# The second mixture's token lists, written as runs of 128 slots

### What does this kernel compute?

```python
logits = x @ router_w.T                       # 2048 tokens x 32 experts
probs = jax.nn.softmax(logits, axis=-1)
rw, sel = jax.lax.top_k(probs, 8)
rw = rw / jnp.sum(rw, axis=-1, keepdims=True)
for e in range(32):                           # a scan in the original
    w_e = jnp.sum(jnp.where(sel == e, rw, 0), axis=-1)
    h = jax.nn.silu(x @ wg[e]) * (x @ wu[e])  # inner width 192
    acc = acc + h @ wd[e] * w_e[:, None]
x = x + acc                                   # x normed ahead of the mixture
```

### What was edited?

For each token tile of 128 and each expert, the whole run of 128 slots from the expert's present count on is written at once: first the tokens of this tile that chose the expert, in order, then numbers of spare rows, which the next tile's run writes over. Partition p of a batch stands for token tile p // 32 and expert p % 32. One matmul of the choice mask with a diagonal of keys puts 128 - i for each chosen token i and 0 for the rest into a row of 128 values for each such pair; 16 rounds of maximum of 8 and replacement sort them. A batch then needs 4 indirect DMAs, one per token tile, each of which waits for the one before. The lists hold token numbers only. The weights, as 32 shares per token, are written behind the 512 values of each token's row in DRAM (rows of 544 values), are gathered with it, and ScalarE reads the column of the tile's expert, by a register, when it scales the result. A gather into a buffer waits for the result of the tile that used it before, where it waited for that tile's transposition.

```diff
+        self.entry = 1 if self.runs else 2
+        self.width = D + (routed if self.runs else 0)
...
-LISTS = TPB * MOE1.top
-def list_tokens(pool, m, b, choices, table):
-    for j in choices:
-        pool.indirect_dma_start(table, bass.IndirectOffsetOnAxis(m["slot1"][:, b, j:j + 1], 0),
-                                m["entry1"][:, b, j, :], None).then_inc(m["listed1"], 16)
+def write_runs(pool, m, b, ids, table, first_wait):
+    for t in range(TPB):
+        if t > 0 or b > 0:
+            pool.wait_ge(m["listed1"], 16 * (b * TPB + t))
+        if t == 0 and first_wait is not None:
+            pool.wait_ge(first_wait, b + 1)
+        pool.indirect_dma_start(table, bass.IndirectOffsetOnAxis(m["run_at"][:, b, t:t + 1], 0), ids, None).then_inc(m["listed1"], 16)
...
 mixture, GpSimd:
             def last_batch():
                 if moe is MOE1:
-                    list_tokens(pool, m, BATCH - 1, range(LISTS), d["slots"])
-                    pool.wait_ge(m["listed1"], 16 * LISTS * BATCH)
+                    write_runs(pool, m, BATCH - 1, m["run_ids"][:, :], d["slots"], None)
+                    pool.wait_ge(m["listed1"], 16 * TPB * BATCH)
...
             def gather(t):
                 u = t % GROUP
-                tiles_done(pool, "rt", t - GROUP + 1)
+                tiles_done(pool, "res" if moe.runs else "rt", t - GROUP + 1)
...
 mixture, ScalarE, each tile:
+                    if moe.runs:
+                        expert = D if isinstance(t, int) and t < KNOWN else \
+                            D - 1 + act.value_load(of_tile[0:1, 1, bass.ds(t, 1)], min_val=1, max_val=E)
                     act.wait_ge(S["down"], t + 1)
                     since(act, emptied[u % RESULTS], emptied_0 + 16 * (g * (GROUP // RESULTS) + u // RESULTS))
-                    of_row = 1.0 / moe.scaling if isinstance(t, int) and t < SHARED else weight[:, bass.ds(t, 1)]
+                    if moe.runs:
+                        of_row = rows[u][:, bass.ds(expert, 1)]
+                    else:
+                        of_row = 1.0 / moe.scaling if isinstance(t, int) and t < SHARED else weight[:, bass.ds(t, 1)]
...
 middle, SyncE, each batch:
-                sp.dma_start(to(r1["rows"]), hn[:, of_batch, :]).then_inc(S["rows_out"], 16)
+                sp.dma_start(to(r1["rows"])[:, :, 0:D], hn[:, of_batch, :]).then_inc(S["rows_out"], 16)
+                sp.wait_ge(S["shared"], b + 1)
+                sp.dma_start(to(r1["rows"])[:, :, D:D + N], share[:, b, :, :]).then_inc(S["rows_out"], 16)
...
 middle, GpSimd:
+            first_norm(3)
             for b in range(BATCH - 1):
-                early = 10 if b == 0 else 4
-                pool.wait_ge(S["slotted"], b + 1)
-                list_tokens(pool, m, b, range(early), r1["slots"])
                 second_norm(b + 1)
-                if b == 0:
-                    first_norm(3)
-                list_tokens(pool, m, b, range(early, LISTS), r1["slots"])
+                write_runs(pool, m, b, run_ids[b][:, :], r1["slots"], S["slotted"])
...
 middle, VectorE (list_experts(b) is gone):
+            def run_starts(b):
+                before = m["before1"]
+                if b == 0:
+                    dve.wait_ge(S["runs"], 16)
                 dve.wait_ge(S["ranked"], b + 1)
+                own.did(v.tensor_copy(base[:, :], ps[:, 3, P:P + 1]))
                 own.did(v.tensor_copy(before[:, 0, :], before[:, TPB, :]))
                 own.wait()
+                own.did(v.scalar_tensor_tensor(m["run_at"][:, b, :], c1["owner"], base[:, 0:1], c1["start"], ALU.mult, ALU.add))
+
+            def pick(b, rounds):
+                for n in rounds:
+                    eight = picks[:, b % 2, 8 * n:8 * n + 8]
+                    src = ps[:, 3, 0:P] if n == 0 else left[:, :]
+                    own.run(v.max(eight, src))
+                    if n < P // 8 - 1:
+                        own.run(v.match_replace(left[:, :], eight, src, 0.0))
+
+            def list_runs(b):
+                of_batch = picks[:, b % 2, :]
+                own.did(v.tensor_scalar(found[:, :], of_batch, -1.0, c1["after"][:, b:b + 1], ALU.mult, ALU.add))
+                own.did(v.scalar_tensor_tensor(empty[:, :], of_batch, 0.0, c1["spare"], ALU.is_equal, ALU.mult))
                 own.wait()
+                own.run(v.scalar_tensor_tensor(found[:, :], of_batch, 0.0, found[:, :], ALU.is_gt, ALU.mult))
+                v.tensor_tensor(run_ids[b][:, :], found[:, :], empty[:, :], ALU.add).then_inc(S["slotted"], 1)
...
             for b in range(BATCH):
                 if b + 1 < BATCH:
                     normed(b + 1)
+                if b > 0:
+                    pick(b - 1, range(PICKS[1], PICKS[2]))
+                    list_runs(b - 1)
                 shift_logits(b)
                 choose_experts(b)
                 if b == 0:
                     add_tables(3)
-                    list_experts(b)
                     statistics(3)
+                run_starts(b)
+                pick(b, range(0, PICKS[0]))
                 if b + 1 < BATCH:
                     softmax(b + 1)
-                if b > 0:
-                    list_experts(b)
-                if b + 1 < BATCH:
+                    pick(b, range(PICKS[0], PICKS[1]))
                     residual(b + 1)
                     hidden(b + 1)
+            pick(BATCH - 1, range(PICKS[0], PICKS[2]))
+            list_runs(BATCH - 1)
...
 middle, TensorE:
-                places(nc, r, MOE1, c, m, m["before1"], 3).then_inc(S["ranked"], 1)
+                mm(ps[:, 3, 0:P], by_run(r["mask"][:, :, :]), c1["key"], start=True, stop=True)
+                mm(ps[:, 3, P:P + 1], by_run(m["before1"][:, 0:TPB, :]), m["ones"][:, 0:1], start=True, stop=True).then_inc(S["ranked"], 1)
```

More of the change, by code:

```diff
@@ L32 @@
 EPS = 1e-5
-SPARE = P
 BLOCKS = TOKENS // P
@@ L55 @@
                   ("cos", TPB * ROT), ("sin", TPB * ROT // 2), ("expert", 32), ("offset0", 8),
-                  ("offset1", 32), ("token", TILES), ("tile", 2)]:
+                  ("token", TILES), ("tile", 2)]:
     CONST[_name] = (_at, _at + _n)
@@ L59 @@
 CONST_COLS = _at
+RUNS = {}
+_at = 0
+for _name, _n in [("key", P), ("spare", P), ("owner", TPB), ("start", TPB), ("after", BATCH)]:
+    RUNS[_name] = (_at, _at + _n)
+    _at += _n
+RUNS_COLS = _at
 class Moe:
@@ L79, in __init__ @@
         self.cols = DC * self.up + len(self.fc) * D
+        self.runs = self.first == 0
+        self.entry = 1 if self.runs else 2
+        self.width = D + (routed if self.runs else 0)
+        self.slots = self.blocks * P
+        self.spare = 2 * P if self.runs else P
 MOE0 = Moe("moe0", 8, 7, 2, 256, 8.0)
@@ L147, in build @@
             dram[n] = {
[L148 to L151, removed]
+                "rows": nc.dram_tensor(f"{n}_rows", (TOKENS + moe.spare, moe.width), F32, kind="Internal").ap(),
+                "sum": nc.dram_tensor(f"{n}_sum", (TOKENS + moe.spare, D), F32, kind="Internal").ap(),
+                "other": nc.dram_tensor(f"{n}_other", (TOKENS + moe.spare, D), F32, kind="Internal").ap(),
+                "slots": nc.dram_tensor(f"{n}_slots", (moe.slots + (P * P if moe.runs else 0), moe.entry), F32, kind="Internal").ap(),
             }
@@ L158, in build @@
         m["tile_steps"] = {n: sem("tile_" + n) for n in "copied rt rth rts wh wl up silu hidden ht hts res".split()}
-        m["slot1"] = sb("slot1", [P, BATCH, TPB * MOE1.top], I32)
-        m["entry1"] = sb("entry1", [P, BATCH, TPB * MOE1.top, 2])
+        m["run_ids"], m["run_at"] = sb("run_ids", [P, P]), sb("run_at", [P, BATCH, TPB], I32)
         m["listed1"] = sem("listed1")
@@ L344, in _ @@
                 d = dram[moe.name]
-                sp.dma_start(d["slots"].rearrange("(b p) e -> b (p e)", p=P), a[moe.name + "_empty"]).then_inc(s_init, 16)
+                sp.dma_start(d["slots"][0:moe.slots, :].rearrange("(b p) e -> b (p e)", p=P), a[moe.name + "_empty"]).then_inc(s_init, 16)
                 for n in ("rows", "sum", "other"):
-                    sp.dma_start(d[n][TOKENS:TOKENS + SPARE, :], a["zero_rows"]).then_inc(s_init, 16)
-            zeros = a["zero_rows"].rearrange("p d -> (p d)").unsqueeze(0).to_broadcast([TILES, P * D])
+                    sp.dma_start(d[n][TOKENS:TOKENS + moe.spare, 0:D], a["zero_rows"][0:moe.spare, :]).then_inc(s_init, 16)
+                if moe.runs:
+                    sp.dma_start(d["rows"][TOKENS:TOKENS + moe.spare, D:moe.width], a["zero_rows"][:, 0:moe.routed]).then_inc(s_init, 16)
+            zeros = a["zero_rows"][0:P, :].rearrange("p d -> (p d)").unsqueeze(0).to_broadcast([TILES, P * D])
             sp.dma_start(dram["moe1"]["other"][0:TOKENS, :].rearrange("(n p) d -> n (p d)", p=P), zeros).then_inc(s_init, 16)
@@ L357, in _ @@
             sp.wait_ge(S["weights"], 16 * len(weights))
-            sp.wait_ge(s_init, 16 * 9)
+            sp.wait_ge(s_init, 16 * 10)
             sp.wait_ge(S["x_saved"], 32 * (BATCH - 1))
@@ L1289, in mixture @@
```

(89 more changed lines are left out.)

### Where does the old version spend its time?

How to read it: one execution, slowest core, us unless ns; L and a number is a source line. 1 busy time by engine, 2 the same in 40 slices (tenths; PEclk the granted TensorE clock), 3 DMA queues, 4 the chain that set the end, 5 groups by cost and what they waited for, 6 DMA issues and landing times. The chain is left out here.

```text
span 1935.7 us, 33637 instructions
## 1 busy us (share of the span) xinstructions
PE 1580.4 (82%) x8846; PEld 1209.1 (62%) x8847; DVE 1348.3 (70%) x2659; ACT 1020.9 (53%) x1941; POOL 893.7 (46%) x654
## 2 busy tenths in 40 slices
PE   5478898998885999999376530999999999999991
PEld 3446666566563677776265420778788878778880
DVE  6736867677663776766564330799999999989992
ACT  1124635455341566665111010788888888888880
POOL 4100010201113225453135575578887887878881
PEclk9588999999986999999655555899999999999996
DMA  9125344354503537655621032587888888998778
GB/s 322 60 78 133 87 112 116 66 153 78 141 2 112 179 129 167 138 100 81 208 77 44 1 107 54 133 208 155 203 178 180 168 176 204 206 227 180 125 124 287
DMA packets 170843, 266.20 MB, mean 138 GB/s; under 512 B 21856, under 2 KB 97504, under 8 KB 169024
## 3 DMA queue, kind: packets, MB, share of 16 engines
q0 software_dynamic: 52624, 113.84, 30.1%
q1 hardware_dynamic: 118128, 151.24, 26.8%
HBM read 150.55 MB, written 87.33 MB: 123 GB/s over the span
## 5 line engine op out<-in xcount | busy, mean ns | idle before, releaser
L1577 DVE TENSOR_TENSOR moe_w_lo<-moe_w_up,moe_w_hi 128x1536 fp32r<-128x1536 f32 (+1 forms) x216 | 408.5, 1891 | 10.6 <-ACT moe_w_hi L1463 10.6
L1463 ACT ACTIVATE moe_w_hi<-moe_w_up 128x1536 fp32r (+3 forms) x216 | 343.1, 1589 | 9.0 <-issue 9.0
L1404 POOL DMA_INDIRECT moe_rows<-moe_rows,moe_ids x200 | 313.0, 1565 | 68.1 <-issue 56.7
L1672 PE MATMUL psum<-moe_w_hi,moe_rows_hi 128*128 128x384 f32 (+1 forms) x864 | 322.9, 374 | 6.5 <-DVE moe_rows_lo L1571 6.5
L1673 PE MATMUL psum<-moe_w_lo,moe_rows_hi 128*128 128x384 f32 (+1 forms) x864 | 304.0, 352 | 0.0
L1674 PE MATMUL psum<-moe_w_hi,moe_rows_lo 128*128 128x384 f32 (+1 forms) x864 | 303.5, 351 | 0.0
L1698 PE MATMUL psum<-moe_w_down,moe_hid_t 128*128 (+1 forms) x544 | 268.6, 592 | 1.8 <-DVE moe_tail_t L1565 1.2
L1420 POOL DMA_INDIRECT moe_other<-moe_res,moe_ids x100 | 166.4, 1664 | 98.6 <-ACT moe_res L1500 28.3
L1420 POOL DMA_INDIRECT moe_sum<-moe_res,moe_ids x100 | 167.6, 1676 | 95.6 <-ACT moe_res L1500 48.4
L1571 DVE TENSOR_TENSOR moe_rows_lo<-psum,moe_rows_hi 128x512 fp32r<-128x512 f32 x216 | 148.9, 689 | 55.5 <-issue 41.3
L707 ACT ACTIVATE prob<-psum,neg_top 128x128 f32<-128x128 f32 (+3 forms) x256 | 133.3, 528 | 87.3 <-DVE neg_top L837 78.9
(11 more groups left out here) (270 smaller groups left out, 2935.8 us busy)
## 6 DMA issues: line engine op xcount, KB each, us to landing
moe_w_up<-in_L_ffn_w_gate SPq DMA_DIRECT2D x32, 384.0 KB
moe_w_up<-in_L_ffn_w_up SPq DMA_DIRECT2D x32, 384.0 KB
q_st<-q_hi SPq DMA_DIRECT2D x64, 128.0 KB, 2.8
k_st<-k_hi SPq DMA_DIRECT2D x64, 128.0 KB, 3.1
k_st<-k_lo SPq DMA_DIRECT2D x64, 128.0 KB, 3.1
q_st<-q_lo SPq DMA_DIRECT2D x64, 128.0 KB, 3.1
moe_w_down<-in_L_ffn_w_down SPq DMA_DIRECT2D x32, 256.0 KB
moe_w_down<-in_L_ffn_w_down SPq DMA_DIRECT2D x64, 128.0 KB
```

What stands on the lines that cost most here:

```text
L1404: pool.indirect_dma_start(rows[u][:, :], None, d["rows"], bass.IndirectOffsetOnAxis(ids[:, t:t + 1], 0)).then_inc(gathered[u], 16)
L1463: sc.activation(w_hi[u % SPLITS][:, :], w_up[:, bass.ds(at * DC, DC), :].rearrange("p a n -> p (a n)"), ACT.Copy).then_inc(T["wh"], 1)
L1577: v.tensor_tensor(w_lo[u % SPLITS][:, :], w_up[:, bass.ds(at * DC, DC), :].rearrange("p a n -> p (a n)"), w_hi[u % SPLITS][:, :].bitcast(F ...
L1672: mm(ps[:, 2 + i, 0:2 * I], hi, w_h, start=(k == 0), stop=False)
```

### How fast was the old version?

| | before |
|---|---|
| median of 3 runs | 1940.17 us (1936.34 to 1944.36) |
| profiled execution, its own time | 1937.6 us |
| its span | 1935.7 us |
| granted TensorE clock, mean | 0.879 |
| TensorE matmul busy | 1580.4 us, 82% |
| VectorE busy | 1348.3 us, 70% |
| ScalarE busy | 1020.9 us, 53% |
| GpSimd busy | 893.7 us, 46% |

### What did the forecast say?

The second mixture can't begin before its lists stand, which GpSimd reads back 53 us after DVE has the last slots. 1940 - 41 - 24 + 5 = 1880 us, 8 times in 10 between 1852 and 1915.

### Did it help?

Change in run time: -3.4%.

The changed kernel takes 1873.12 us (median of 4 runs, 1867.75 to 1878.25) where the kernel before takes 1938.26 us in the runs beside it (4 runs, 1932.46 to 1944.36): a ratio of 0.9663, 95% interval 0.9622 to 0.9705. Faster, by 65 us. The span of the profiled execution falls by 64.2 us, from 1935.7 to 1871.5.

A forecast was written before the change was run, and what follows sets the result against it.

The forecast's parts named there:

- 41 us behind the middle stage: Between the last batch's slots and GpSimd's list read-back: 53 us shrink to 12, a gain of about 41 us.
- 24 us inside it: Middle batches: about 12 and 18 us of softmax waits return, about 2 us a batch lost to rounds; some 24 net.
- 5 us of loss in the second mixture: Second mixture's gathers: rows longer by a sixteenth cost little, with 5 us allowed over 160 tiles.
- the last four runs at 2.7 us each: Last batch's four scatters in sequence: 1.0 us issue, 1.4 landing, 0.3 gap, so 2.7 us each, 11 in all.
- The waits ahead of the attention softmax: Middle batches: of unexplained waits of 16.2 and 23.7 us, about 12 and 18 us come back without the scatter trains.
- the rounds of maximum: Sorting on 128 columns: 16 rounds at 0.6 us, 10 us a batch; about 2 us a batch lost in middle batches.
- nearly even in the last batch: Last batch, mask to list: 10 us of rounds in place of 12 us from mask to slots, counted as even.
- Each wait ends about 4 us after a train: Middle stage: both attention softmax waits end about 4 us after a train of scatters does.
- The added register load is hidden: Second mixture, ScalarE: one more register load a tile between a 1.5 us split and the result, counted as nothing.
- The other side: Second mixture loop: load not hidden, longer rows delay GpSimd, 0.5 us a tile, 80 us, about 1955 us; slower 0.07.

### Why the prediction held, and which of its terms were off

The forecast was 1880 us for a measured 1873 us: two gains, 41 us behind the middle stage and 24 us inside it, and 5 us of loss in the second mixture. Both gains are there, at 33 and 32 us, and the loss isn't. Two terms missed by 8 us in opposite directions, and that they cancel, which leaves the total within 7 us, is luck.

**The main cause** is that GpSimd no longer issues 128 scatters, most of them back to back. In their place stand 16, called runs here, each of which writes 128 slots at once into every list. In the kernel before the scatters cost twice.

- Behind the middle stage they were a queue. DVE had the last batch's slots 53.2 us before GpSimd could read the lists back; with 16 runs, of which only four are left at that point, it is 21.2 us. When the first three batches' scatters were issued at that point as well, with all the rest as before, the 128 and the last landing took 166.5 us, 1.3 us each, and the kernel 2021.2 us.
- Inside the middle stage their trains held up the other engines. In that same run, with the old ranking code kept and only the trains gone, the part from the first attention softmax to the last slots fell from 192.3 us to 148.1 us. The other way round, 20 additional scatters back to back in each of two batches of the changed kernel brought the delays back and 39 us with them (1912.2 us).

Point by point:

- *The queue behind the middle stage would shrink by 41 us.* The mechanism held. The size didn't: it was 33 us, because the step that put the last four runs at 2.7 us each, taken from a landing seen in the kernel before, left out that these four run beside the second mixture's first weight loads. They took 19.9 us, not 11. With the loads held until the lists had landed, they took 2.5 us each; yet the kernel took 1871.1 us, the same, as the loads then slowed the table and the first rows. The Trainium skill ("DMA: Bandwidth & Descriptors", section "Anatomy of one DMA — SWDGE (gpsimd) path") puts the fixed part of a DMA issued by GpSimd at about 2.0 us, most of it the confirmation that the data has landed; by that page the chain of four would be an estimated 8 us. The traces come near it where the loads are held back (2.5 us a link, of which 0.96 us is issue), and not beside the loads (5 us a link).
- *The waits ahead of the attention softmax (16.2 and 23.7 us) would give 30 us back, the rounds of maximum that sort the runs would take some 6.* The trains cost more than the two waits: 44 us in the run that took them out, as the last batch's own steps, 12.5 us from the last count over its mask of choices to its slots, fell to 7.0 us as well. The rounds cost more too: 0.72 us each, where I estimated 0.6, and the new code as a whole about 12 us over the stage (3.7 us a batch from norm to norm, where I allowed 2). It came out nearly even in the last batch, as forecast, only against a list step that trains had slowed (13.8 us for 12.5). Net 32 us, not 24.
- *Each wait ends about 4 us after a train.* That was read as a mark of the cause, and it held: with 20 extra 8-byte scatters TensorE's last unexplained idle time ended 4 us after the train too, with 20 of 512 bytes 1 us after it. The softmax came some 13 us later still, by ordinary work that was left to do.
- *The added register load is hidden and longer rows cost 5 us.* The load is hidden: ScalarE begins the result 0.1 us before the 1.48 us split ahead of it ends, and is idle ahead of the result for 6.2 us over all 160 tiles. The longer rows cost nothing that the trace shows: the second mixture took 702.2 us for 702.4, and GpSimd's gathers and adding scatters 647.9 us for 647.0.
- *The other side, 0.5 us a tile lost in the loop,* didn't come about, for the reason in the point before.

What stays open is what a train holds up. In its stretches TensorE shows idle times of up to 11 us ahead of matmuls that wait for nothing in the trace, and ScalarE and DVE stand still with it. Whether it takes scatters without a pause or only many in a given time isn't separated either: 10 in a batch, each waiting for the one before, left TensorE no more of it than the changed kernel has. The Trainium skill ("Runtime: NRT & Kernel Launch", section "Instruction fetch mechanics") says that each engine's sequencer fetches its next code by a DMA queue of its own and that this is mostly hidden; a fetch held up by the scatters would look like these rows, but no run here isolates it.

### What carries over to other kernels?

Count GpSimd's indirect DMAs, not their bytes: each took it about 1.3 us here for 8 bytes a piece as for 512, and so here a list written in a few long pieces, though only one number in sixteen that they write is an entry that stays (128 tokens with 8 choices each, of 128 x 128 numbers in an indirect DMA), beats one that is exact and written entry by entry. Idle times that the trace puts down to nothing, on several engines at once and beside such a train, were here a cost of the train, and taking the train out of the stage, alone, shows how much. And when a transfer is moved or shortened where others start, ask what they will meet: holding the weight loads back freed the lists by 9.8 us and cost the table and the first rows 7.4 us of that.

### What did the runs show of the hardware that was not expected?

- Scatters issued back to back by GpSimd slow engines that have no part in them: from one batch's second norm to the attention softmax of the next 23.6 us became 44.3 us with 20 scatters of 8-byte pieces and 41.4 us with 20 of 512-byte pieces; with 8-byte scatters that each waited for the last it was 23.9 us.
- An indirect scatter of 128 pieces of 512 bytes landed sooner than one of 128 pieces of 8 bytes side by side in 1 KB: with each waiting for the one before, links of 2.6 to 4.0 us in the middle stage (2.5 us behind it, where the weight loads were held back) against 4.7 and 4.9 us on average in the two batches. It isn't the 8 bytes alone: the kernel before's last scatter, of 8-byte pieces spread over the lists, was seen landed 1.4 us after its issue ended.
- Behind a train of 20 of those 8-byte scatters a single run of 64 KB was seen landed 17.0 us after its issue ended; behind a train of 20 of 512-byte pieces it was 1.6 us, which is usual in the same stage. The cause is open.
